# Score matmuls on 32-row tiles of TensorE instead of zero-padded 128-row operands

### Which function is being tuned?

```python
q = tanh(y @ W_Q) * (PI / 4)          # one number per token and head
k = tanh(y @ W_K) * (PI / 4)
V = y @ W_V                           # 16 heads x 64
cos_KV = cumsum(cos(k) * V, axis=1)
sin_KV = cumsum(sin(k) * V, axis=1)
heads = (cos(q) * cos_KV + sin(q) * sin_KV) / (cos(q) * cumsum(cos(k)) + sin(q) * cumsum(sin(k)) + EPS)
out = einsum('deh,bthe->btd', W_O, heads)
```

### What does the change do?

The score matmul reads its 32 rows of `k_mix` and of `q_head` directly and is placed at rows 32g of the array. Group g and its neighbour in a pair use different rows and different banks. `k_group`, its zero fill, its ScalarE copies and its semaphore go; `k_mix` becomes an fp32r tile, and VectorE overwrites it only after all score matmuls of the batch before. The wait for the zero fill of `q_group` moves into `q_groups`.

```diff
-        k_mix, q_mix = sb("k_mix", [P, T]), sb("q_mix", [P, T])
-        k_group = sb("k_group", [P, G, T], F32R)
+        k_mix, q_mix = sb("k_mix", [P, T], F32R), sb("q_mix", [P, T])
...
-            for x in (k_group, q_group):
-                last = nc.gpsimd.memset(x[:, :, :].bitcast(F32), 0.0)
-            last.then_inc(s_gzero, 1)
+            nc.gpsimd.memset(q_group[:, :, :].bitcast(F32), 0.0).then_inc(s_gzero, 1)
...
                 n = c * G + g
                 if n == 0:
-                    pe.wait_ge(s_kgrp, done(b, 1, 1))
+                    pe.wait_ge(s_kmix, done(b, 1, 1))
                     pe.wait_ge(s_qhead, done(b, 1, 1))
                 if n >= 2:
                     pe.wait_ge(s_wts, done(b, C * G, n - 1))
-                mm(ps[:, 5 + n % 2, :].rearrange("p (h t) -> p h t", t=P), k_group[:, g, c * P:(c + 1) * P],
-                   q_head[:, :, c * P:(c + 1) * P], start=True, stop=True).then_inc(s_wmm, 1)
+                rows = slice(32 * g, 32 * (g + 1))
+                mm(ps[:, 5 + n % 2, :].rearrange("p (h t) -> p h t", t=P), k_mix[rows, c * P:(c + 1) * P],
+                   q_head[rows, :, c * P:(c + 1) * P], start=True, stop=True,
+                   tile_position=(32 * g, 0)).then_inc(s_wmm, 1)
...
-            def k_groups(b):
-                act.wait_ge(s_kmix, done(b, 1, 1))
-                act.wait_ge(s_gzero, 1)
-                for g in range(G):
-                    rows = slice(32 * g, 32 * (g + 1))
-                    last = copy(k_group[rows, g, :], k_mix[rows, :])
-                last.then_inc(s_kgrp, 1)
-
             def q_groups(b):
                 act.wait_ge(s_qmix, done(b, 1, 1))
+                if b.reg is None and b.fixed == 0:
+                    act.wait_ge(s_gzero, 1)
...
-                k_groups(b)
...
                 if not first:
-                    dve.wait_ge(s_kgrp, done(b + -1, 1, 1))
+                    dve.wait_ge(s_wmm, done(b + -1, C * G, C * G))
                 stack(k_mix[:, :], round_hi[:, :], kt_ps, lo_k).then_inc(s_kmix, 1)
```

More of the change, by code:

```diff
@@ L205, in tower @@
             sem(n) for n in ("k_rep_ready", "den_products", "den_ready", "rden_ready", "fqn_ready", "q_rep_ready"))
-        s_ktp, s_khi, s_kmix, s_kgrp = (sem(n) for n in ("k_turned", "k_hi_ready", "k_mix_ready", "k_group_ready"))
+        s_ktp, s_khi, s_kmix = (sem(n) for n in ("k_turned", "k_hi_ready", "k_mix_ready"))
         s_qtp, s_qhi, s_qmix, s_qhead, s_qgrp = (
```

### What did one profiled run look like?

How to read it: one execution, slowest core, us unless ns; L and a number is a source line. 1 busy time by engine, 2 the same in 40 slices (tenths; PEclk the granted TensorE clock), 3 DMA queues, 4 the chain that set the end, 5 groups by cost and what they waited for, 6 DMA issues and landing times.

```text
span 411.1 us, 8832 instructions
## 1 busy us (share of the span) xinstructions
PE 384.1 (93%) x3280; PEld 335.4 (82%) x3280; DVE 309.6 (75%) x639; ACT 181.0 (44%) x386; POOL 89.5 (22%) x137
## 2 busy tenths in 40 slices
PE   3288999999999999999999999999999999999995
PEld 1177788988799888988799788998789887998794
DVE  3648876789847996689939897489957898358993
ACT  2137565624535343544445345453446345352220
POOL 5810130005300341005300143004400013000331
PEclk9999999999999999999999999999999999999997
DMA  6600010001010010101010010100010000100002
GB/s 196 202 3 3 0 54 2 0 2 55 2 53 0 17 41 0 51 0 53 0 51 0 0 53 0 51 0 26 26 41 10 0 0 0 53 2 2 1 7 96
DMA packets 8260, 11.82 MB, mean 29 GB/s; under 512 B 1050, under 2 KB 6960, under 8 KB 8240
## 3 DMA queue, kind: packets, MB, share of 16 engines
q1 hardware_dynamic: 6288, 5.94, 4.3%
q0 software_dynamic: 1536, 4.33, 3.6%
q10 hardware_dynamic: 416, 1.28, 1.0%
HBM read 7.36 MB, written 4.19 MB: 28 GB/s over the span
## 4 chain that ended last, share of the span: by engine, by line
PE 89%; DVE 4%; POOL 3%; issue 1%; ACT 1%; DMA 1%; DVEq 0%; SPq 0%
PE ps L366 83%; PE ps L413 4%; DVE y L858 3%; POOL emb L298 2%; PE ps L392 2%; DMA idx_sb<-in_idx 1%; ACT k_group L660 1%; POOL k_group L330 0%; POOL q_group L330 0%; DVE y_lo L866 0%; DVE wqkv_lo L972 0%; ACT y_hi L660 0%; POOL ln_rstd L323 0%; DVE ln L845 0%; PE ps L397 0%
## 5 line engine op out<-in xcount | busy, mean ns | idle before, releaser
L929 DVE TENSOR_TENSOR wts<-ps,cst 128x512 f32<-128x512 f32 x128 | 82.0, 682 | 5.2 <-PE ps L366 5.1
L366 PE MATMUL ps<-wo_hi,at_hi 128*128 128x256 f32 x256 | 73.7, 288 | 0.0
L660 ACT ACTIVATE at_hi<-ps 128x512 fp32r<-128x512 f32 x64 | 38.2, 597 | 79.9 <-PE ps L366 79.2
L320 POOL TENSOR_TENSOR ln_ve<-ln_mv,cst 128x2 f32<-128x2 f32 (+1 forms) x33 | 7.3, 222 | 299.8 <-DVE ln_mv L850 299.8
L366 PE MATMUL ps<-wo_lo,at_hi 128*128 128x256 f32 x256 | 72.2, 282 | 0.0
L366 PE MATMUL ps<-wo_hi,at_lo 128*128 128x256 f32 x256 | 72.1, 282 | 0.0
L660 ACT ACTIVATE V<-ps 128x352 f32<-128x352 f32 (+1 forms) x96 | 43.2, 452 | 63.9 <-PE ps L366 63.8
L366 PE MATMUL ps<-wts,V 128*64 128x128 f32 x1024 | 70.0, 279 | 0.0
L366 PE MATMUL ps<-wqkv_hi,y_hi 128*128 128x352 f32 x192 | 67.2, 350 | 1.7 <-DVE y_lo L866 1.7
L366 PEld LDWEIGHTS ps<-wts,V 128*64 128x64 f32 x1024 | 54.6, 137 | 16.0 <-issue 13.4
L366 PE MATMUL ps<-wqkv_lo,y_hi 128*128 128x352 f32 x192 | 62.5, 326 | 0.0
(11 more groups left out here) (83 smaller groups left out, 594.5 us busy)
## 6 DMA issues: line engine op xcount, KB each, us to landing
out_h<-outb SPq DMA_DIRECT2D x7, 512.0 KB, 2.8
V<-in_wqkv ACTq DMA_DIRECT2D x1, 1056.0 KB, 5.0
outb<-in_wo SPq DMA_DIRECT2D x1, 1024.0 KB, 7.8
emb<-in_table,idx_cur POOLq DMA_INDIRECT x32, 2.8
raw_ff<-in_wff SPq DMA_DIRECT2D x1, 256.0 KB, 2.7
out_h<-outb SPq DMA_DIRECT2D x1, 256.0 KB, 2.1
out_h<-outb SPq DMA_DIRECT2D x2, 128.0 KB, 1.7
cst<-in_consts ACTq DMA_DIRECT2D x1, 198.5 KB, 2.7
```

Of the source, the lines that this page charges most:

```text
L320: nc.gpsimd.tensor_tensor(ln_ve[which][:, c], ln_mv[which][:, c, 1], cols[0], ALU.add).then_inc(s_ve[which], 1)
L366: return nc.tensor.matmul(*args, skip_group_check=True, **kw)
L660: return nc.scalar.activation(dst, src, ACT.Copy)
L929: tt(wts[:, c % 2, g * HG:(g + 1) * HG, :], ps[:, 5 + n % 2, :].rearrange("p (h t) -> p h t", t=P), causal.unsqueeze(1).to_broadcast([P, H ...
```

### What were the times without the change?

| | |
|---|---|
| Time, median of 3 runs | 412.62 us (412.13 to 412.64) |
| Span of the profiled execution | 411.1 us, 8832 instructions |
| TensorE matmul busy | 384.1 us (93%), 3280 instructions |
| VectorE busy | 309.6 us (75%) |
| ScalarE busy | 181.0 us (44%) |
| GpSimd busy | 89.5 us (22%) |
| Granted TensorE clock | 9 tenths or more in 39 of 40 slices, 7 in the last |
| Score matmuls (q_head, k_group) | 128, busy 41.2 us |

### What did the forecast say?

The prediction took TensorE to bound the kernel, 83% of the chain that ended last being its matmul line. From 412.6 us it took 5 us for the score matmuls and 1.5 at the start: about 406.2 us, range 402 to 411.

### Did it help?

Change in run time: +0.38%.

The changed kernel takes 413.88 us (six runs, 413.25 to 415.39), against 412.53 us before (six runs, 411.95 to 412.74): the ratio is 1.0038, 95% interval 1.0025 to 1.0052. By these medians it is slower by 1.35 us, where 406.2 us was forecast. The profiled execution, at 413.25 us, was the fastest of the six; its span is 411.4 us.

The account below looks back on a forecast made before the run.

Parts of the forecast that it names:

- the first term: Score matmuls on TensorE: 64 pairs get shorter as two row tiles run together, 5 us saved in all.
- a change of tile shape costs about 0.09 us: TensorE, next to score pairs: the next matmul starts 0.07 us before the modelled end, not 0.16, costing about 0.09 us.
- about 0.42 us: Each score pair on row tiles: one matmul, 0.40 us less 0.07, plus 0.09 for the shape change on entry.
- 0.6 was to be gained: Score pairs per batch: three before attention tiles save 0.14 us each, five between full-array work 0.04 each; 0.6 us.
- the two tiles run together: Score pairs: the two row tiles run at once, as neighbouring 32-column tiles do; a pair then takes one matmul, 0.40 us.
- The rival that was named: Score pairs: row tiles run one after another, about 0.65 us per pair, ending near 420 us; slower was given 0.11.
- The gain at the start: Kernel start: GpSimd's 1.82 us zero fill and TensorE's 0.8 us wait for copies go; 1.5 of 2.6 us counted.

Follow-up runs that it names:

- reordered row-tile run: The changed kernel, row tiles everywhere, with seven of each batch's eight score-matmul pairs issued right before attention tiles, behind the projections: 426.89 us, ratio 1.0353.

### Why was the prediction wrong?

The forecast was 406.2 us: 5 us saved in the score matmuls and 1.5 us at the start. It came out at 413.88 us, slower by 0.38%. The sign was wrong in the first term.

- **Main cause: going into the 32-row shape and out of it again costs TensorE about 0.39 us per pair, where 0.18 was counted; the halved streaming gives back 0.23.** With the row tiles taken back (all 128 rows contracted, without padding) and everything else of the change kept, the kernel took 409.77 us, so the tiles themselves cost 4.1 us. With row tiles left only in the three pairs of each batch that stand right before 64-column attention tiles it took 409.63 us. So the loss lies in the other five pairs of a batch, which stand between full-array matmuls.
- **The step that failed: "a change of tile shape costs about 0.09 us", and a pair then "about 0.42 us".** The 0.09 us, by which the first start in a new shape comes later, was right and holds on both sides. The prediction added it on entry, and counted it on exit too: it took one pass as the full array's 0.40 us, with the next start 0.07 us ahead of its end. What it put at nothing is that the first pass in a new shape is also 0.10 us longer. On entry the first 32-row pass is modelled at 497 ns, not at the 396 of the full array from which it was sized, so the next start came 0.43 us after the pair's and not 0.33. On exit the first full-array matmul takes 0.39 us instead of 0.28, so the second starts 0.22 us after it and not 0.12. Together 0.62 us instead of 0.42, against 0.46 before.
- **The same sum with the measured terms.** In the batch from 165.94 us on, five pairs lose 0.12 to 0.17 us each and three gain 0.03 to 0.05: 0.64 us lost, where 0.6 was to be gained; 5.1 us over eight batches. One batch of the traces grew by 0.56 us (47.37 to 47.93), 4.5 us over eight, and putting the tiles back gave 4.1 us in the measured time; the local sum is the upper of the three.
- **The cost is at the borders of the shape, not in the 32 rows.** When every pair was issued twice in a row, the second pair took 0.23 us, about the 0.22 us that one 512-column matmul adds to a run of them, its passes were as short as full-array ones (median 392 ns), and the 0.09 us ahead of the pairs and the 0.10 us behind them stayed. A pair moved right behind the 32-column state tiles, with one border less, shortened its stretch by 0.19 us.
- **Where the 0.10 us may come from.** In the trace after, the weights of a matmul inside the projections are loaded 0.12 us ahead of it; those of the first matmul behind a border start to load only with it (173.94 for the pair, 174.37 for the projection behind it), 0.18 and 0.19 us each. A load that is no longer hidden would explain the longer first pass on both sides. No run tried it.
- **It could have been read in the trace before.** Its timeline, with the attention tiles between full-array matmuls:

```profile
183.34 1.09 PE L366 MATMUL ps<-wts,V 128*64 128x128 f32 x16
184.36 0.43 PE L366 MATMUL ps<-wqkv_hi,y_hi 128*128 128x352 f32 x1
184.63 0.32 PE L366 MATMUL ps<-wqkv_hi,y_lo 128*128 128x352 f32 x1
184.79 0.32 PE L366 MATMUL ps<-wqkv_lo,y_hi 128*128 128x352 f32 x1
```

  The first full-array matmul takes 0.43 us where the next take 0.32, and the step from 184.36 to 184.63 is 0.27 us where the next is 0.16. The prediction looked at the first start behind a change of shape and not at the second one.
- **That the two tiles run together was right**: 0.50 us for a pair whose single matmul takes 0.497. The Trainium skill's page "TensorE: Matmul & The Clock Gate", section "Measured speedup vs the span model", has a pack last one matmul and about 4 ns per further tile; the trace agrees.
- **The rival that was named, tiles one after another at 420 us, did not happen.** The side it stood for came from shape changes. The Trainium skill's page "TensorEngine Tiling (Array Packing)", section "Key Properties", says that changing the tiling mode drains TensorE while changing the tile alone does not; these traces agree in kind: the first start in a new shape comes 0.09 us later than inside one. The 0.10 us of the longer first pass come on top.
- **The gain at the start was right in kind and too small.** 1.5 us of 2.6 was counted as reaching the end; the change without row tiles gained 2.9 us (409.77 against 412.71 for the kernel before, timed beside it). GpSimd's timeline after:

```profile
16.39 0.73 POOL L322 TENSOR_TENSOR ln_rstd<-ln_ve,cst 128x2 f32<-128x2 f32 x1
```

  Before, `ln_rstd` began at 19.13 us, 2.74 later: 1.74 us of it is the missing fill (the fill behind it began that long after it), and the rest a gather issue of 1.64 us that took 0.95 in this trace and in that of the full-array run, and indices that landed 0.32 us earlier (0.06 in that run). The wait of 0.8 us for ScalarE's copies, which became 0.2, comes on top. This hid most of the loss: 413.88 is 412.53 less some 2.8 us, plus 4.1 us.

### What carries over to other kernels?

A tile shape that halves the streaming of a matmul pays only where the array is in that shape for long enough, or changes its shape there anyway: count the borders, on both sides, from the second start behind an existing change of shape, before counting the columns saved. Here 0.23 us of streaming saved per pair bought two borders of about 0.19 us each, where the full array had none. An estimate from the run with doubled pairs: two pairs in a row would add 0.09 + 0.66 + 0.10 = 0.85 us, against 0.92 for two on the full array, so two in a row is about where this shape begins to pay; no run compared the two. Moving work to save a border changes when the next engine gets its input; with masks and layer norm in one program order on VectorE, moving the pairs cost 10.4 us on the full array, more than all the borders.

### What did the hardware show that was not expected?

- The first pass behind a change of tile shape is 0.10 us longer, into the 32-row shape and out of it: 497 ns instead of 392 for 512 columns on 32 rows (first and second pairs of the run with doubled pairs), 0.39 us instead of 0.28 for 256 columns on the full array behind a pair. The next shape starts about 0.07 us before the modelled end of the last pass, where a start inside the projections lies 0.16 us before it.
- VectorE's work ended with GpSimd's fill. The four `tensor_scalar` of `lb_tiles` took 5.34 us beside two fills and 3.68 us beside one; VectorE's row and that of GpSimd's last fill, in the trace before and then after:

```profile
7.58 5.34 DVE L966 TENSOR_SCALAR lb_tiles<-y,cst 128x256 fp32r<-128x256 f32 x4
10.96 1.82 POOL L330 MEMSET q_group<- 128x2048 f32 x1
```

```profile
7.19 3.68 DVE L959 TENSOR_SCALAR lb_tiles<-y,cst 128x256 fp32r<-128x256 f32 x4
8.90 1.82 POOL L328 MEMSET q_group<- 128x2048 f32 x1
```

  Both end about 0.15 us behind the last fill (12.92 and 12.78 us; 10.87 and 10.72 us), and nearly all of the difference is in the fourth instruction, 4.41 and 2.67 us where the second and third took 0.33 to 0.34. The Trainium skill's page "SBUF — State Buffer", section "SBUF: two separate sides", tells of a port pair that GpSimd and some VectorE operations hold one at a time; that this is what happens here was not tried.
- Behind a wait of 1.87 us in the reordered row-tile run the granted clock of a 5 us stretch was 0.66 on average, and 352-column matmuls went from 0.32 to 0.49 us apiece, with 0.29 us from start to start instead of 0.16: the lower of the two levels, 1.2 GHz, against 2.4 GHz.
